# A GNN kernel on one core: who clears the PSUM banks and who adds the weight parts in the counting stage

## What was changed

PE clears a bank itself: ahead of the first matmul of a use it multiplies zeros by zeros (495 columns, start=True), after waiting until ACT has copied out the use 8 earlier. ACT's clears and their semaphore are gone. The three weight parts are added by GpSimd, two additions per group, when the group's five uses are out; DVE's reduction is gone.

```diff
--- before.py
+++ after.py
@@ -316,7 +316,6 @@
         all_made = sem("all_made")
         all_used = sem("all_used")
         bank_done = sem("bank_done")
-        bank_clear = sem("bank_clear")
         raw_out = sem("raw_out")
         w_summed = sem("w_summed")
         tallied = sem("tallied")
@@ -408,6 +407,7 @@
         any_added = sem("any_added")
         any_psum = sem("any_psum")
         src_taken = sem("src_taken")
+        w_part = sem("w_part")
 
         block = ctx.enter_context(nc.Block())
 
@@ -480,6 +480,19 @@
                 g.tensor_tensor(mat_lo[:, k, :], mat[:, k, :], mat_hi[:, k, :].bitcast(F32),
                                 ALU.subtract).then_inc(mat_lo_ready, 1)
 
+        def pool_count(pool):
+            g = nc.gpsimd
+            for use in range(GROUPS * NT):
+                n, st = divmod(use, NT)
+                if st == NT - 1:
+                    pool.wait_ge(raw_out, use + 1)
+                    lo, size = n * GD, group_size(n)
+                    raw = raw_w[n % 2][0:T2, :, :, 0:size]
+                    to = weights_c[0:T2, :, lo:lo + size]
+                    g.tensor_tensor(to, raw[:, :, 0, :], raw[:, :, 1, :], ALU.add).then_inc(w_part, 1)
+                    pool.wait_ge(w_part, n + 1)
+                    g.tensor_tensor(to, to, raw[:, :, 2, :], ALU.add).then_inc(w_summed, 1)
+
         def pool_l0(pool):
             g = nc.gpsimd
             pool.wait_ge(tallied, 1)
@@ -536,6 +549,16 @@
             pe.wait_ge(x_split, 1)
             multiply(pe, 0, bank_for)
 
+        def clear_bank(pe, use):
+
+            if use >= BANKS:
+                pe.wait_ge(raw_out, use - BANKS + 1)
+            elif use == NT:
+                pe.wait_ge(biased, NT)
+            nothing = zeros[0:T, :].bitcast(BF)
+            nc.tensor.matmul(PS[:, use % BANKS, 0:GD * COEF], nothing[:, 0:P], nothing[:, 0:GD * COEF],
+                             start=True, stop=False, skip_group_check=True)
+
         def pe_count(pe):
 
             for g in range(GROUPS):
@@ -546,7 +569,7 @@
                     for st in range(NT):
                         use = g * NT + st
                         if n == 0:
-                            pe.wait_ge(bank_clear, use + 1)
+                            clear_bank(pe, use)
                         for c in block:
                             a, z = window(c, lo, hi)
                             base = first_dst(c)
@@ -565,7 +588,7 @@
             pe.sem_inc(all_used, CREDIT)
             for g in range(GROUPS):
                 for st in range(NT):
-                    pe.wait_ge(bank_clear, g * NT + st + 1)
+                    clear_bank(pe, g * NT + st)
                 with pe.Fori(0, CH // 2) as s_:
                     for j in range(2):
                         pe.wait_ge(all_made, s_ * 2 + (g * CH + j + 1))
@@ -714,17 +737,7 @@
                 act.wait_ge(xt_psum, b + 1)
                 nc.scalar.copy(x_hi[:, b * 4 * T:(b + 1) * 4 * T], PS[:, b, 0:4 * T]).then_inc(xt_ready, 1)
             round_matrix(act, 0)
-            act.wait_ge(consts, 7)
-            act.wait_ge(x_split, 1)
-
-            def clear(bank):
-                nc.scalar.copy(PS[:, bank, 0:GD * COEF], zeros[:, 0:GD * COEF]).then_inc(bank_clear, 1)
-
-            for bank in range(NT):
-                clear(bank)
             round_tiles(act, 0, 1)
-            for bank in range(NT, BANKS):
-                clear(bank)
             round_matrix(act, 1)
             for use in range(GROUPS * NT):
                 g, st = divmod(use, NT)
@@ -735,9 +748,6 @@
                 if st == 0 and g >= 2:
                     act.wait_ge(w_summed, g - 1)
                 nc.scalar.copy(raw_w[g % 2][0:T2, st, :, 0:n], sums_[:, R:COEF, :]).then_inc(raw_out, 1)
-                if use + BANKS < GROUPS * NT:
-                    act.wait_ge(raw_out, use + 1)
-                    clear(use % BANKS)
 
         def act_l0(act):
 
@@ -878,17 +888,8 @@
             split_tiles(dve, 0, 1)
             dve.wait_ge(plan_ready, 1)
 
-        def sum_weights(dve, g):
-
-            lo, n = g * GD, group_size(g)
-            dve.wait_ge(raw_out, (g + 1) * NT)
-            nc.vector.tensor_reduce(weights_c[0:T2, :, lo:lo + n],
-                                    raw_w[g % 2][0:T2, :, :, 0:n].rearrange("p s j n -> p s n j"), X,
-                                    ALU.add).then_inc(w_summed, 1)
-
         def dve_count(dve):
             v = nc.vector
-            summed = 0
             for c in range(0, CH, BATCH):
                 if c >= RING:
                     dve.wait_ge(chunk_used, c + BATCH - RING)
@@ -899,11 +900,6 @@
                 for n in range(BATCH):
                     v.tensor_scalar(hot_src[:, at + n, :, :], src_no[0:T, :, :], cols[:, SRC, c + n:c + n + 1], None,
                                     ALU.is_equal).then_inc(chunk_made, 1)
-                if c + BATCH > GROUP_CHUNKS[summed][-1] + 6:
-                    sum_weights(dve, summed)
-                    summed += 1
-            for g in range(summed, GROUPS):
-                sum_weights(dve, g)
 
         def dve_count_all(dve):
             v = nc.vector
@@ -1760,6 +1755,7 @@
         @block.gpsimd
         def _(pool):
             pool_front(pool)
+            pool_count(pool)
             pool_l0(pool)
             pool_l2(pool)
             pool_l3(pool)
```

## What the kernel has to compute

```python
def L0(x, heads, tails, rel):                      # 8 relations, both directions
    H = einsum('rod,nd->rno', W_rel, x) + b_rel[:, None, :]
    agg = segment_sum(H[rel, tails], heads) + segment_sum(H[rel + R, heads], tails)
    return relu(x @ W_self.T + b_self + agg)

def L1(x, edge_row, edge_col, edge_val):           # weighted sum over edges
    s = (x @ U * s_) @ Vt
    return relu(segment_sum(s[edge_col] * edge_val[:, None], edge_row) + bias)

x = layernorm(x + L0(x, src, dst, edge_type_8))
x = layernorm(x + L1(x, src, dst, edge_weight))
x = layernorm(x + L2(x, edge_attr_64, src, dst))   # gather, message, two batch norms
x = layernorm(x + L3(x, src, dst))                 # two attention layers and an MLP
```

## The kernel as it stood

| what | value |
|---|---|
| time, median of 3 runs | 1606.81 us (1602.99 to 1608.02) |
| profiled execution: its own time / span | 1610.63 us / 1608.8 us |
| PE busy | 1386.4 us, 86% of the span |
| DVE busy | 751.1 us, 47% |
| ACT busy | 570.2 us, 35% |
| POOL busy | 191.1 us, 12% |
| mean granted clock of PE | 0.936 |

### Profiler output for the unedited kernel

One profiled execution on the slowest core, in us unless ns is written; L12 is line 12 of the kernel. 1 busy time (PEld: TensorE's weight loads), 2 busy tenths in 40 slices (PEclk: granted clock), 3 DMA queues, 4 the chain that ended last, 5 costly groups with the idle time before them and its releaser, 6 DMA issues.

```text
span 1608.8 us, 19533 instructions
## 1 busy us (share of the span) xinstructions
PE 1386.4 (86%) x6308; PEld 957.6 (60%) x6308; DVE 751.1 (47%) x1437; ACT 570.2 (35%) x1203; POOL 191.1 (12%) x204
## 2 busy tenths in 40 slices
PE   4687799999999999629999988939899799999493
PEld 4566678788888878415555556636466464566351
DVE  5778524443444345448888872131333312332604
ACT  2455523222222222016666662321255320554110
POOL 0100000000000000037666750000000000000000
PEclk9899989999999999759999999959999999999797
DMA  3000001011101101347666740040300001100000
GB/s 105 28 1 1 1 33 65 33 56 41 65 32 35 62 32 53 112 121 200 189 194 189 202 137 1 0 136 0 118 1 1 0 0 54 51 0 0 0 1 32
DMA packets 47190, 95.93 MB, mean 60 GB/s; under 512 B 27036, under 2 KB 27164, under 8 KB 43414
## 3 DMA queue, kind: packets, MB, share of 16 engines
q1 hardware_dynamic: 34085, 52.35, 9.8%
q0 software_dynamic: 13040, 42.74, 9.2%
HBM read 92.51 MB, written 2.56 MB: 59 GB/s over the span
## 4 chain that ended last, share of the span: by engine, by line
PE 73%; DVE 13%; ACT 6%; issue 3%; DMA 3%; DVEq 0%; SPq 0%; POOL 0%; POOLq 0%; ACTq 0%; PEldq 0%
PE PS L510 14%; PE PS L654 12%; PE PS L1561 5%; PE PS L1540 5%; PE PS L1515 4%; PE PS L1526 4%; PE PS L1190 4%; PE PS L1549 3%; PE PS L553 3%; PE PS L1260 2%; PE PS L1599 2%; DVE arena L1340 2%; PE PS L1592 2%; PE PS L1250 2%; PE PS L622 2%
## 5 line engine op out<-in xcount | busy, mean ns | idle before, releaser
L1131 POOL DMA_INDIRECT arena<-x_plus_b_e,src_now x163 | 163.4, 1003 | 73.7 <-issue 36.5
L553 PE MATMUL PS<-keyed,hot_src 125*128 125x286 bf16 (+21 forms) x1215 | 112.4, 250 | 36.8 <-DVE hot_src L900 18.5
L510 PE MATMUL PS<-mat_hi,x_hi 128*125 128x512 f32 x340 | 137.2, 404 | 7.1 <-DVE mat_lo L807 4.3
L510 PE MATMUL PS<-mat_lo,x_hi 128*125 128x512 f32 x340 | 136.2, 400 | 0.0
L510 PE MATMUL PS<-mat_hi,x_lo 128*125 128x512 f32 x340 | 135.6, 399 | 0.0
L828 DVE TENSOR_TENSOR h_tmp<-PS,b_row 125x512 f32<-125x512 f32 x80 | 55.3, 692 | 171.7 <-PE PS L510 171.7
L1340 DVE TENSOR_TENSOR arena<-PS,arena 125x512 f32<-125x512 f32 x163 | 112.3, 689 | 40.3 <-PE PS L1177 35.2
L1709 DVE CUSTOM_DVE_ANT_0 arena<-PS,pairs 125x625 f32<-125x625 f32 x80 | 64.7, 808 | 142.2 <-PE PS L1540 141.9
L1625 ACT ACTIVATE arena<-arena 125x625 f32<-125x625 f32 x80 | 65.4, 817 | 179.0 <-DVE arena L1713 179.0
L553 PEld LDWEIGHTS PS<-keyed,hot_src 125*128 125x128 bf16 x1215 | 91.3, 100 | 58.1 <-ACT PS L721 22.6
L1190 PE MATMUL PS<-arena,hot_dst 125*125 125x512 f32 x184 | 98.7, 629 | 6.4 <-DVE hot_dst L1363 6.4
(11 more groups left out here) (194 smaller groups left out, 2410.0 us busy)
## 6 DMA issues: line engine op xcount, KB each, us to landing
xT<-in_L_W_rel SPq DMA_DIRECT2D x16, 1024.0 KB, 4.9
annex<-in_L_W SPq DMA_DIRECT2D x4, 2048.0 KB, 9.8
xT<-in_edge_attr SPq DMA_DIRECT2D x83, 62.5 KB
b_row<-in_L_b_rel SPq DMA_DIRECT2D x16, 250.0 KB
arena<-x_plus_b_e,src_now POOLq DMA_INDIRECT x163, 3.8
xN<-in_x SPq DMA_DIRECT2D x2, 1250.0 KB
annex<-in_L_Wq SPq DMA_DIRECT2D x2, 1024.0 KB
annex<-in_L_Wk SPq DMA_DIRECT2D x2, 1024.0 KB
```

Source lines behind the costliest of these rows:

```text
L510: mm = nc.tensor.matmul(PS[0:T, bank, :], a[:, at:at + T], b[:, k, :], start=(k == 0 and n == 0), stop=(k == KD - 1 and n == 2))
L553: mm = nc.tensor.matmul(PS[:, use % BANKS, (a - lo) * COEF:(z - lo) * COEF], hot_src[:, c % RING, st, :], keyed[:, c % RING, a - base:z - ...
L1131: g.indirect_dma_start(out=x_src[:, j, :], out_offset=None, in_=xb_rows, in_offset=bass.IndirectOffsetOnAxis(ap=src_now[:, half, j:j + 1], ...
```

## Forecast, written ahead of the run

PE was taken to set the counting stage's pace: 26.4 us of idle time to win, less about 16 us for clears and about 4 us for remaining waits, giving 1600.5 us, range 1595 to 1607.

## Timing with the edit

New time over old: 0.9862, so faster.

The changed kernel takes 1584.28 us (median of 4 runs, 1583.42 to 1584.87) against 1607.21 us: ratio 0.9862, 95% interval 0.9844 to 0.9880, 22.9 us faster. The forecast was 1600.5 us, with 1595 as the lower end.

The account below looks back on a forecast made before the run.

Parts of the forecast that it names:

- The direction and the mechanism: Counting stage: waits for DVE and ACT nearly go and PE sets the pace; chance of a faster kernel 0.62.
- The price of the clears: Counting stage on PE: 70 products of 495 columns, at 0.23 us per matmul of 512 columns, cost about 16 us.
- idle time taken for all that can be won: Counting stage: of PE's 36.8 us idle, the 26.4 us inside the stage are all the change can win.
- The 4 us kept back for remaining waits: Counting stage: about 4 us of waits remain, as DVE sets the pace in the first group and GpSimd disturbs it.
- GpSimd does disturb DVE: Counting stage: GpSimd slows DVE; while it made mat_lo, four comparisons took 3.21 us instead of 1.18 us.
- GpSimd's 28 additions: Weight parts in the counting stage: an add of 225 takes 0.7 us, 28 of them 19 us.
- One loop through PE, ACT's copies and DVE's sum: Experiments' theory for the counting stage: this loop makes a group take 10 us; without ACT's clears about 7 us.

## Looking back

### Why the prediction was wrong in its size

**The main cause.** The change gains 22.9 us because PE runs the counting stage without a gap: 117.0 us instead of 138.5 us in the two profiled executions, 21.5 us less (some 3 us of these are PE's clock, see below). Both kinds of gap came from ACT, which spent 1.17 us on each bank because it also cleared it (about 0.5 us without): DVE waited for ACT's copies in the midst of its batches and starved PE, and at the edges of the groups PE waited for the clears. With PE's clearing alone, and the sums left on DVE, the kernel took 1586.8 us and the stage 117.5 us; with GpSimd's adding alone, 1594.7 us and 125.0 us. So clearing on PE makes the gain, and GpSimd's adding brings nothing measurable on top of it: the times of that run, 1584.3 to 1592.0 us, overlap those of the whole change, 1583.4 to 1584.9 us.

**The direction and the mechanism were right.** It was forecast that DVE's and ACT's waits would nearly go and PE set the pace. They went: PE's idle time inside the stage fell from 26.4 us to nothing.

**The price of the clears was right.** 70 products of 495 columns were put at 16 us, from a matmul of 512 columns at 0.23 us. Doubling every clear made the stage 14.4 us longer, 0.206 us each.

**The step that failed: idle time taken for all that can be won.** The forecast took PE's 112.4 us of busy time as work and the 26.4 us of idle time in the stage as the upper bound, which left 10 us after the clears. The work is less. The distances between the starts of neighbouring matmuls show it: in the changed kernel, from 60 us on, where the granted clock is up, a matmul of 286 columns is followed by the next 124 ns later and one of 11 columns 28 ns later (medians), though they are recorded with 286 and 172 ns. At the median distance of each width the 1215 matmuls add up to 99.8 us. After the last matmul before a stall PE is still shown as busy, so each of the 39 stalls of before (26 ended by ACT, 13 by DVE) shows about 0.16 us shorter than it is. Before, the starts behind the stalls came 32.8 us later than at those distances, 22.3 us of it behind ACT and 10.4 us behind DVE; only 26.4 us of this is booked as idle time. So the bound was too low by 6.4 us of stalls that hid in the busy time, and by 3.0 us of PE's clock. With them the stage adds up: 32.8 us of stalls and 3.0 us of clock, less 14.4 us for the clears, make 21.4 us, against 21.5 us measured. The forecast's own sum, 26.4 - 16 - 4, was 6.4 us.

Two other readings would have come nearer beforehand. The matmuls of the stage have 226,490 columns, summed over the kernel's windows; at 13.95 us for 60 matmuls of 512 columns, 0.454 ns a column, they are an estimated 103 us of work, not 112 (still 3 us above the 99.8 us; those were f32 products, these are bf16). And the weight loads' idle time showed 22.6 us of waits for ACT and 22.5 us for DVE, of which 10.9 us lie before the first counting matmul: 34.2 us of stalls in the stage instead of 26.4, and 1.4 us more than the starts give.

The Trainium skill, page "Perfetto Trace Analysis", section "Identifying the Most-Contended Engine", says that matmul busy time is a poor measure of how near TensorE is to its limit, because matmuls are pipelined, and names the share of the peak rate and the busy share of the weight loads in its place. The traces agree: the matmuls' busy time is 112.4 us before and 112.9 us after, though the stage lost 21.5 us.

**The 4 us kept back for remaining waits were not needed.** The waits that remained in the changed kernel fell on DVE, 6.7 us for PE. GpSimd does disturb DVE, as forecast: four comparisons beside an addition took 2.01 us instead of 1.26 us, as the timeline of the changed kernel shows:

```profile
90.63 1.35 DVE L897 TENSOR_TENSOR keyed<-hot_win,coef 125x1144 bf16<-125x1144 bf16 x1 [0.33 <-PE PS L576]
...
91.26 1.16 POOL L492 TENSOR_TENSOR weights_c<-raw_w 126x225 f32<-126x225 f32 x1 [6.62 <-ACT raw_w L750]
91.89 2.01 DVE L901 TENSOR_SCALAR hot_src<-src_no,cols 125x640 bf16<-125x640 f16 x4
92.50 0.64 POOL L494 TENSOR_TENSOR weights_c<-weights_c,raw_w 126x225 f32<-126x225 f32 x1
...
95.09 1.26 DVE L901 TENSOR_SCALAR hot_src<-src_no,cols 125x640 bf16<-125x640 f16 x4
```

Over the stage the 160 comparisons took 60.4 us, against 51.6 us with PE's clearing alone, where GpSimd adds nothing. GpSimd's 28 additions took 22.7 us, for which 19 us were forecast. PE is the one that all wait for, so this costs nothing: the stage took 117.0 us with GpSimd's adding and 117.5 us without. The Trainium skill, page "SBUF — State Buffer", section "Who interferes with whom", says that a DVE instruction in a two-port mode and a GpSimd instruction shut each other out for the length of an instruction. These lines fit it; whether that lock is the cause, no run here shows.

**PE's clock: about 3 us that the forecast left out.** Before, the granted clock was 0.83 between 85 and 95 us and again between 105 and 115 us, and 1.00 in the windows around them: for 3.4 us each time it stood at 1.2 instead of 2.4 GHz. In the 10 us ahead of each, PE was busy 6.98 and 7.71 us. Both times a run of 66 matmuls was caught that lies on the chain that ended last; it took 8.26 and 8.07 us, while like runs at 1.00, with as many columns to within 2%, took 6.62 us (chain of before):

```profile
64.76 6.62 PE PS L553 x66
...
84.74 8.26 PE PS L553 x66
...
106.07 8.07 PE PS L553 x66
...
145.99 6.62 PE PS L553 x66
```

After, the clock is 1.00 from 65 to 165 us; the first 5 us of the stage are at 0.50 in both kernels. By the distances between the starts, matmuls at the lower clock cost 5.5 us before and 2.5 us after. So some 3 us of the 21.5 us between these two executions are clock and not waiting. None of the other traces, two of which still have stalls, shows such a drop between 65 and 165 us; whether the executions of before that were not profiled had one, and what brought it on, stays open. Between 80 and 160 us (columns: us of the window, then busy us and instructions of PE, PEld, DVE, ACT and POOL, granted clock, DMA share, GB/s), first before, then after:

```profile
80.00:160.00 80.00, 65.37 (x720) 53.33 (x720) 62.41 (x120) 46.03 (x120) 0.00 (x0) 0.96 0.01 1
```

```profile
80.00:160.00 80.00, 80.00 (x913) 66.65 (x910) 73.85 (x134) 27.91 (x100) 16.80 (x20) 1.00 0.01 2
```

PE does 913 matmuls and clears in the time of 720 matmuls.

**Two waits, added, not one loop.** One loop through PE, ACT's copies and DVE's sum had been supposed before the experiments, which either half of the change would open. But moving DVE's sum six chunks later, with all work left on its engines, took the kernel to 1594.7 us and the stage from 138.5 to 124.1 us. Of these 14.4 us, 10.4 us are the waits on DVE, which the matmuls' idle time had put at 8.3 us, and 3.9 us are clock. GpSimd's adding alone did the same (1594.7 us, the stage 125.0 us). In both runs PE still waited for ACT's clears, 18 us by the idle time and 22.3 us by the starts. These waits go only when ACT no longer clears: 22.3 us less 14.4 us for PE's own clears leave 7.9 us, against the 7.1 us from 124.1 to 117.0 us, where the changed kernel had 0.9 us more of the lower clock.

### What to carry to other kernels

Cost a stage of many short matmuls by their columns, or by a dense stretch of like matmuls, and take what remains of the stage as waiting; the idle time between matmuls left out some 0.16 us at each stall here. Compare the granted clock of the two stretches before the whole difference is put down to waits. When an engine is slow at giving back buffers, look at everybody who waits for it: taking a piece of its work (here the clears) onto the bound engine can be a gain although that engine then has more to do. And before work is moved to another engine, try moving the point in the program at which it waits.

### What the runs showed of the hardware

A matmul of 11 columns is recorded with 168 ns at the least, but where nothing interrupts, the next one starts 28 ns later (median of 35 in the changed kernel); 110 columns take 48 ns, 286 columns 124 ns, and the clear of 495 columns 209 ns (medians; the granted clock is 1.00 for all but the first 5 us of that stage). Each of these matmuls has a weight load of its own, recorded with 97 ns (median). Short matmuls with a new weight load each are thus cheap when nothing interrupts them, at least in runs as short as here (up to a dozen below 80 columns), and a stall costs about 0.16 us more than the idle row of the matmuls shows.

Clearing 495 columns of a bank cost ScalarE 0.575 us (median of its 70 copies of zeros, before) and TensorE 0.206 us (by doubling each clear).
